# Sort pass of a four-layer graph network: one-hot rows from TensorE products over five PSUM banks and a ScalarE Relu, instead of VectorE compares

## The chip, the cores and the metric

The kernel runs on one core of a Trainium2 chip. The metric is the device time of one execution in microseconds (us), the median of several runs. A core has five engines with an instruction queue each: TensorE (PE, its weight loads are PEld), VectorE (DVE), ScalarE (ACT), GpSimd (POOL) and SyncE (SP), which here only issues DMAs. They meet through semaphores.

## The reference

Four graph layers run one after the other on 12,500 nodes with 16 features and 412,500 edges; each adds a residual and a layer norm. What matters for this change is only that each layer sums messages of edges by destination node:

```python
edge_index = jnp.stack([src, dst])
x = _layernorm(x + _L0_gnn_ref(x, src, dst, edge_type_8, ...))      # segment_sum of A[type] @ x[src] by dst, then a GRU cell
x = _layernorm(x + _L1_gnn_ref(x, edge_attr_16, ..., src, dst, 12500))  # weights from edge attributes
x = _layernorm(x + _L2_gnn_ref(x, ..., edge_index, edge_type_8))    # relational convolution, twice
x = _layernorm(x + _L3_gnn_ref(x, edge_index, ...))                 # sheaf layer, sums at both ends
```

Before the layers the kernel sorts the edges into tiles, so that each layer can gather and sum with matrix products against one-hot matrices. The change is inside this sort; the layers are not touched.

## The kernel before

**Blocks and quads.** Nodes lie in 98 blocks of 128. Four blocks are a quad; there are 25 quads. A block's edges are laid into 40 tiles (NT) of 128 slots by the source's group of 320 nodes, 39 groups, and one tile of self edges.

**The scatter.** A step takes 5 tiles (C) of edges for each of the 4 blocks of a quad and sends their records (attributes and four fields) to sorted places in memory. ACT makes keys and copies fields into a ring of 8 steps (`prepare`), SP loads attributes into the ring (`load_attrs`), DVE compares keys with group numbers (`find`, L824), PE counts (`count`), DVE works out each record's slot (`place`, L845 to L885) and POOL issues one indirect DMA per tile and block, 20 a step (L655). A ring slot is free again when POOL is through with the step that used it 8 steps earlier: POOL counts up `scattered` as it goes, and ACT, DVE and SP wait for it. A quad has about 7 steps; all steps with pads at the end are 176, so 3520 DMAs.

**The build.** Each engine's program does, per turn of its loop, the scatter steps of quad n+1 and then the four blocks of quad n, in program order (`one_quad`, then `build` on DVE, `turn` and `count_sources` on PE, `take_rows` on ACT, `move_blocks` on SP). For a block, SP loads the sorted records (`load_records`); DVE makes the codes of the records as f16 columns (L918, L919); PE turns each of the 40 columns of two fields into rows that are the same on all partitions (L767), ACT copies them from two PSUM banks to SBUF (L702, L706); DVE compares them with a number per partition and writes one-hot matrices in fp8: `sel_t` (L932) and the three windows of the code (L941, L943). PE turns `sel_t` back (L770), ACT stores it as `sel` (L711). DVE also splits 15 columns of source numbers into one-hots for a histogram (L908), and makes edge-type one-hots (L925). SP stores the block, 2568 KB to `stream` and 660 KB to `tail`. What is built has two buffers (`made`).

Of the kernel before, what the change touches and what calls it, by code (L numbers as in the profile page):

```python
# [17 lines left out]
F16, F8 = mybir.dt.float16, mybir.dt.float8e4  # L18
# [452 lines left out]
def sort_pass(nc, m, e, attr, rec, stream, tail):  # L471

    with ExitStack() as ctx:
# [22 lines left out]
        code = sb("code", [P, 2, 2, NT], F16)  # L496
        rows_code = sb("rows_code", [P, NT, P], F16)
        rows_dst = sb("rows_dst", [P, NT, P + 2], F16)
# [16 lines left out]
        ps_late_all = pb("ps_late", [P, 512])  # L515
        ps_late_sums = ps_late_all[:, 0:Q * (C + 1)].rearrange("p (q c) -> p q c", q=Q)
# [4 lines left out]
        hist = ps_hist[:, 0:BLOCKS]  # L521

        (keys_ready, fields_ready, idx_ready, scattered, hot_made, counted, taken, late_made, late_counted, step,
         rows_ready, rows_taken, codes_made, built, passed, sp_passed, base_made, ring_made, spill_made,
         dve_passed, pe_passed, act_passed, sel_t_made, codes_used, sources_taken, ends_made, ends_summed, hist_done) = (
# [4 lines left out]
                "act_passed", "sel_t_made", "codes_used", "sources_taken", "ends_made", "ends_summed", "hist_done"))  # L530
        landed = [m.dma_sem(f"sort_landed{k}") for k in range(2)]
        attr_in, rec_in, stored, wiped = (m.dma_sem(f"sort_{n}") for n in ("attr_in", "rec_in", "stored", "wiped"))
        LINKS = 14
        READY = 4 + 2 * C + Q
        ROW_GROUPS = NT // 4
        GROUPS_ALL = 3 * ROW_GROUPS
        THIRD = GROUPS // 3
# [26 lines left out]

        with nc.Block() as block:
            @block.sync
            def _(sp):
                rows = attr.rearrange("(t p) f -> p t f", p=P)

                def load_attrs(n):  # L570
                    i0, i1 = quad_range(sp, n)
                    t0 = first_tiles(sp, n)
                    with sp.Fori(i0, i1) as i:
                        sp.wait_ge(attr_in, i * (16 * Q))
                        sp.sem_inc(sp_passed, 1)
                        sp.wait_ge(scattered, i + 1)
                        sp.sem_inc(sp_passed, 1)
                        for q in range(Q):
                            sp.dma_start(ring[:, place_of(i), q, :, 0:D].squeeze(1),
                                         rows[:, tiles(t0[q] + local(i, i0) * C, C), :]).then_inc(attr_in, 16)  # L580

                def load_records(b, n, q):
# [6 lines left out]
                                 [bass.ds(n, 1), :, :, :].squeeze(0)).then_inc(rec_in, 16)  # L589

# [10 lines left out]
                def move_blocks(n, blocks):  # L601
# [17 lines left out]
                with sp.Fori(i0, i1) as i:  # L619
# [4 lines left out]
                    for q in range(Q):  # L624
                        sp.dma_start(ring[:, place_of(i), q, :, 0:D].squeeze(1), rows[:, 0:C, :]).then_inc(attr_in, 16)
# [38 lines left out]
            def _(act):  # L664
# [29 lines left out]

                def take_rows(b, h):
                    for n in range(GROUPS_ALL):
                        at = 4 * (n % ROW_GROUPS)
                        act.wait_ge(rows_ready, b * GROUPS_ALL + n + 1)
                        if n < ROW_GROUPS:
                            if n == 0:  # L700
                                act.wait_ge(sel_t_made, b)
                            nc.scalar.copy(rows_dst[:, at:at + 4, 0:P], ps_rows[:, n & 1, :, :]).then_inc(rows_taken, 1)  # L702
                        elif n < 2 * ROW_GROUPS:
                            if n == ROW_GROUPS:
                                act.wait_ge(codes_used, b)
                            nc.scalar.copy(rows_code[:, at:at + 4, :], ps_rows[:, n & 1, :, :]).then_inc(rows_taken, 1)  # L706
                        else:
                            if n == 2 * ROW_GROUPS:
                                act.wait_ge(stored, b * 32 + 32)
                            act.sem_inc(act_passed, 1)  # L710
                            nc.scalar.copy(hots(h)[:, ST_SEL + at * P:ST_SEL + (at + 4) * P].rearrange("p (k n) -> p k n", n=P),  # L711
                                           ps_rows[:, n & 1, :, :], saturate=False).then_inc(rows_taken, 1)

                prepare(0)
                with act.Fori(0, QUADS - 1) as n:
                    prepare(n + 1)
                    for q in range(Q):
                        take_rows(n * Q + q, q & 1)
                pads()
                for b in range((QUADS - 1) * Q, BLOCKS):  # L720
                    take_rows(b, b & 1)

            @block.tensor
            def _(pe):
# [23 lines left out]
                def one_quad(n):  # L748
                    i0, i1 = quad_range(pe, n)
                    count(i0 + n)  # L750
# [4 lines left out]
                def turn(b, h):  # L755
                    pe.wait_ge(codes_made, b + 1)
                    for n in range(GROUPS_ALL):
                        pe.wait_ge(rows_taken, b * GROUPS_ALL + n + 1)
                        if n == 2 * ROW_GROUPS:
                            pe.wait_ge(sel_t_made, b + 1)  # L760
                        if n >= 2 * ROW_GROUPS:
                            pe.sem_inc(pe_passed, 1)
                        for k in range(4):
                            j = 4 * (n % ROW_GROUPS) + k
                            if n < 2 * ROW_GROUPS:
                                what = 1 - n // ROW_GROUPS
                                last = mm(ps_rows[:, n & 1, k, :], code[:, h, what, j:j + 1].to_broadcast([P, P]),  # L767
                                          m.ident_h[:, :], start=True, stop=True)
                            else:
                                last = mm(ps_rows[:, n & 1, k, :], hots(h)[:, ST_SELT + j * P:ST_SELT + (j + 1) * P],  # L770
                                          m.ident_b[:, :], start=True, stop=True)
                        last.then_inc(rows_ready, 1)
# [7 lines left out]

                mm(hist, m.zeros[:, 0:P], m.zeros[:, 0:BLOCKS], start=True, stop=False, skip_group_check=True)
                pe.sem_inc(ends_summed, 2)
                one_quad(0)
                with pe.Fori(0, QUADS - 1) as n:
                    one_quad(n + 1)
                    for q in range(Q):
                        turn(n * Q + q, q & 1)
                        count_sources(n * Q + q, q & 1)
                for b in range((QUADS - 1) * Q, BLOCKS):
                    turn(b, b & 1)  # L790
# [5 lines left out]
            def _(dve):  # L796
# [12 lines left out]
                for q in range(Q):  # L809
                    v.tensor_scalar(key_bias[:, :, q], m.minus_first[:, 0:QUADS], 3.0 * NT, -float(q * P * NT), ALU.mult, ALU.add)\  # L810
                        .then_inc(ring_made, 1)
                dve.wait_ge(ring_made, READY)
# [98 lines left out]

                def build(b, h):
# [4 lines left out]
                    dve.wait_ge(rec_in, b * 16 + 16)  # L917
                    v.tensor_copy(code[:, h, 0, :], recb[:, h, :, D + 1:D + 2].squeeze(2))  # L918
                    v.tensor_scalar(code[:, h, 1, :], recb[:, h, :, D + 2:D + 3].squeeze(2), m.minus_first[:, bass.ds(b, 1)],  # L919
# [1541 lines left out]
```

## Time and profile before

| | us |
|---|---|
| median of 3 runs (15327.15 to 15352.2) | 15346.96 |
| the profiled execution's own time | 15360.92 |
| its span, first to last instruction | 15359.2 |
| PE, DVE, ACT, POOL busy in the span | 11670.1, 12429.2, 7641.6, 4794.6 |
| first and last indirect DMA of the scatter start at | 307.1, 5187.6 |

The scatter fills the stretch from 307 to 5188 us, a third of the execution; the blocks are built in the same stretch, and the last two after it. The layers follow. A busy share over the whole span says little about the sort, so its rows are read from windows inside it.

### The profile page before, as it was taken

Reading aid. Unit: us, or ns where it says so; the run is one execution under the profiler, and the core shown is the slowest. Engines: PE = TensorE matmul, PEld = TensorE weight load, DVE = VectorE, ACT = ScalarE, POOL = GpSimd, SP = SyncE. Lnnn points to the kernel's source line nnn. Section 1 sums busy time; section 2 is a strip of 40 time slices with the busy share of each in tenths; the row PEclk is TensorE's granted clock in tenths of the full one; section 3 lists DMA queues with packets and bytes.
Section 4 is the critical chain, followed back from the end, with each engine's and each line's share of the span. In section 5 each row is a group of like instructions: output and inputs, shape, how many; then the busy total and the mean of one; then the engine's idle time right before and its main releaser. Section 6 shows DMA issues by size and latency. Waiting matters only on the chain. (4 is left out here: it accounts for less than half of the span.)

```text
span 15359.2 us, 448340 instructions
## 1 busy us (share of the span) xinstructions
PE 11670.1 (76%) x153933; PEld 9024.8 (59%) x153934; DVE 12429.2 (81%) x20485; ACT 7641.6 (50%) x16914; POOL 4794.6 (31%) x4771
## 2 busy tenths in 40 slices
PE   1444444444444499789999979979969999999998
PEld 0233333333333366578888856656648888888886
DVE  4677777777777688778888878878869999999998
ACT  2333333334433366556666646656635555555554
POOL 1777777777777400011111100000001111111111
PEclk9555555555555699999999989999979999999999
DMA  8223333323333388622222258868853232322222
GB/s 229 73 84 91 91 92 92 91 84 91 92 92 92 114 228 228 186 104 107 104 105 110 104 169 236 235 194 235 235 121 85 84 85 83 85 82 82 83 83 70
DMA packets 1708076, 1893.32 MB, mean 123 GB/s; under 512 B 979785, under 2 KB 1415579, under 8 KB 1682683
## 3 DMA queue, kind: packets, MB, share of 16 engines
q1 hardware_dynamic: 1588957, 1851.74, 40.8%
q0 software_dynamic: 116864, 39.75, 1.7%
q14 instruction: 148, 1.21, 0.0%
q10 hardware_dynamic: 2078, 0.15, 0.0%
q8 instruction: 29, 0.48, 0.0%
HBM read 1443.55 MB, written 447.40 MB: 123 GB/s over the span
## 5 line engine op out<-in xcount | busy, mean ns | idle before, releaser
L655 POOL DMA_INDIRECT rec<-sort_ring,sort_idx x3520 | 3669.8, 1043 | 1515.0 <-issue 1405.2
L1299 DVE TENSOR_TENSOR e_full<-e_feats,e_masks 128x3840 bf16<-128x3840 bf16 x1179 | 2525.1, 2156 | 336.6 <-ACT e_feats L1257 275.1
L1212 PE MATMUL e_acc<-e_full,e_sel 128*128 128x384 bf16 (+1 forms) x11760 | 2120.9, 328 | 263.9 <-DVE e_full L1299 263.8
L1448 PE MATMUL e_acc<-e_outer,e_sel 128*128 128x272 f32 x7840 | 1895.9, 397 | 3.9 <-DVE e_outer L1543 3.9
L767 PE MATMUL sort_ps_rows<-ident_h,sort_code 128*128 128x128 f16 x7840 | 1067.5, 308 | 994.1 <-DVE sort_code L919 820.8
L1255 ACT CAST e_masks<-e_kind 128x1280 bf16<-128x1280 fp8e4 x1179 | 1482.6, 1258 | 619.1 <-DVE e_full L1299 574.3
L941 DVE TENSOR_SCALAR sort_made<-sort_rows_code,code_of 128x1664 fp8e4<-128x1664 f16 x882 | 1642.9, 1935 | 0.0
L1448 PEld LDWEIGHTS e_acc<-e_outer,e_sel 128*128 128x128 f32 x7840 | 1461.3, 190 | 279.2 <-issue 4.1
L1212 PEld LDWEIGHTS e_acc<-e_full,e_sel 128*128 128x128 fp8e4 x11760 | 1060.4, 97 | 926.1 <-issue 291.2
L767 PEld LDWEIGHTS sort_ps_rows<-ident_h,sort_code 128*128 128x128 f16 x7840 | 682.1, 132 | 1371.2 <-issue 754.9
L732 PE MATMUL sort_ps_count<-sort_hot,upper_b 128*128 x400 | 232.9, 582 | 1330.8 <-DVE sort_hot L824 1330.8
L1543 DVE TENSOR_TENSOR e_outer<-e_recb,e_feats 128x2720 f32<-128x2720 f32 x393 | 1173.2, 2985 | 0.5 <-issue 0.5
L1199 PEld LDWEIGHTS e_got<-own,e_hot 128*128 128x128 fp8e4 x34578 | 1037.8, 96 | 196.7 <-issue 81.9
L2018 ACT CAST sheaf_xt<-sheaf_ps_xt 102x512 bf16<-102x512 f32 x981 | 574.0, 585 | 1139.0 <-PE sheaf_ps_xt L2092 1121.5
L1199 PE MATMUL e_got<-own,e_hot 128*128 128x48 bf16 x34578 | 1063.9, 183 | 49.5 <-DMA e_hot<-stream 42.4
L702 ACT CAST sort_rows_dst<-sort_ps_rows 128x512 f16<-128x512 f32 x980 | 526.5, 586 | 1132.7 <-PE sort_ps_rows L767 1130.9
L2119 PE MATMUL sheaf_ps_v<-w3v,sheaf_hid 128*128 128x32 f32 x7840 | 1066.0, 281 | 0.6 <-ACT sheaf_hid L2023 0.6
L670 ACT ACTIVATE sort_keys<-key,sort_key_bias x800 | 173.0, 287 | 1749.6 <-POOLq L651 1357.6
L2119 PEld LDWEIGHTS sheaf_ps_v<-w3v,sheaf_hid 128*128 128x128 f32 x7840 | 982.8, 197 | 62.7 <-issue 6.9
L2143 PE MATMUL sheaf_by_src<-sheaf_msg,sheaf_hot_t 128*128 128x16 bf16 x33939 | 1007.3, 170 | 1.6 <-issue 1.6
L2143 PEld LDWEIGHTS sheaf_by_src<-sheaf_msg,sheaf_hot_t 128*128 128x128 bf16 x33939 | 971.3, 96 | 1.7 <-issue 1.7
L2023 ACT ACTIVATE sheaf_hid<-sheaf_ps_h,b 128x512 f32<-128x512 f32 x981 | 674.1, 687 | 536.1 <-PE sheaf_ps_h L2101 534.7
(451 smaller groups left out, 23061.9 us busy)
## 6 DMA issues: line engine op xcount, KB each, us to landing
e_hot<-stream SPq DMA_DIRECT2D x888, 480.0 KB, 3.8
stream<-sort_made SPq DMA_DIRECT2D x98, 2568.0 KB
e_sel<-stream SPq DMA_DIRECT2D x1176, 160.0 KB, 2.8
e_st<-stream SPq DMA_DIRECT2D x99, 1888.0 KB, 7.3
sheaf_gather<-stream SPq DMA_DIRECT2D x393, 384.0 KB, 3.1
e_hot<-stream SPq DMA_DIRECT2D x294, 448.0 KB, 3.5
tail<-sort_made SPq DMA_DIRECT2D x98, 660.0 KB
sheaf_by_dst<-tail SPq DMA_DIRECT2D x491, 128.0 KB, 3.0
```

The source lines that it names most:

```text
L655: nc.gpsimd.indirect_dma_start(out=rec[q], out_offset=bass.IndirectOffsetOnAxis(ap=idx[:, s, q, c:c + 1], axis=0), in_=ring[:, s, q, c, :] ...
L767: last = mm(ps_rows[:, n & 1, k, :], code[:, h, what, j:j + 1].to_broadcast([P, P]), m.ident_h[:, :], start=True, stop=True)
L941: v.tensor_scalar(hot3[:, js, k, :], rows_code[:, js, :], m.code_of[:, k:k + 1], None, ALU.is_equal, saturate=False)
L1199: last = mm(got[q & 1][:, n * 3 * D:(n + 1) * 3 * D], now[:, at * P:(at + 1) * P], rows, start=k == 0, stop=k == spread - 1)
L1212: last = mm(acc[h][:, 0:cols_all], now[:, n * P:(n + 1) * P], full[q & 1][:, n, :], start=j == 0, stop=j == NT - 1)
L1255: nc.scalar.copy(masks[q & 1][:, :, :, :], kinds.unsqueeze(3).to_broadcast([P, BATCH, TYPES, D]))
L1299: v.tensor_tensor(full[q & 1][:, :, 0:cols].rearrange("p j (t k f) -> p j t k f", t=TYPES, k=3), feats[q & 1][:, :, :, :].unsqueeze(2).to_ ...
L1448: last = mm(acc[h][:, 0:cols], sel[q & 1][:, n, :], outer[q & 1][:, n, :], start=j == 0, stop=j == NT - 1)
L1543: v.tensor_tensor(outer[q & 1][:, :, :].rearrange("p j (w f) -> p j w f", f=D), recb[h][:, js, 0:AW].unsqueeze(3).to_broadcast(shape), fea ...
L2023: nc.scalar.activation(hid[k][:, :], ps_h[:, :], ACT.Relu, bias=m.b1[:, 0:1]).then_inc(hid_ready, 1)
L2119: last = mm(ps_v[:, at:at + 2 * D], hid[s & 1][:, c * P:(c + 1) * P], m.w3v[:, :], start=False, stop=True, skip_group_check=True)
L2143: last = mm(src_sums((5 * j >> 1) + r), now_t[:, c, r * P:(r + 1) * P], parts[:, p, c, 1, :], start=False, stop=False, skip_group_check=True)
```

## The change

The one-hots of a block are now made from products. For a value x and a place p, the quantity 1 - (x - p)^2 is 1 where they are equal and 0 or less elsewhere (both are whole numbers), so Relu of it is the one-hot. Written out, it is a product of three rows (x^2 in two f16 parts, and x) with three lines that depend on p, plus a bias per partition.

- DVE (`columns`) makes the three columns of both fields, one block ahead; PE turns them (`turn_cols`, two products), ACT copies them to SBUF (`take_cols`), SP sends them to memory (`lines`, 120 partitions) and back as three partitions of 10240 values (`lay_rows`).
- PE (`spread`) multiplies three-row weights with 512 columns at a time, 40 products a block, into five PSUM banks: the two of before and three that the counting uses between times (`row_banks`). ACT takes each with one Relu and writes fp8 straight into `made` (41 a block), where before it copied 30 times.
- DVE no longer makes `sel_t` and the code one-hots (L932, L941, L943). It makes `sel` itself, in one TENSOR_TENSOR over 128x5120.
- PE's counting of the next quad waits until ACT has emptied the shared banks. The edge fields are kept as 16-bit integers instead of f32. Some constants are made once.

The diff, cut to its core (lines of the constants, of semaphore names and of renamed variables are left out):

```diff
...
+                def lay_rows(b, h):
+                    sp.wait_ge(cols_taken, b + 1)
+                    sp.wait_ge(rows_ready, b * GROUPS_ALL + GROUPS_ALL)
+                    sp.dma_start(lines[h].rearrange("r j w n -> (r j) w n"), cols_t[:, :, :]).then_inc(lines_out, 16)
+                    sp.wait_ge(lines_out, b * 16 + 16)
+                    sp.dma_start(rows[h][0:3, :, :, :], lines[h]).then_inc(rows_in[h], 16)
...
                     load_records(n * Q + 1, n, 1)
+                    lay_rows(n * Q, 0)
                     for q in range(blocks):
-                        store(n * Q + q, q & 1)
+                        if q + 1 < blocks:
+                            lay_rows(n * Q + q + 1, (q + 1) & 1)
                         if q + 2 < blocks:
                             load_records(n * Q + q + 2, n, q + 2)
+                        store(n * Q + q, q & 1)
...
                 def take_rows(b, h):
+                    act.wait_ge(stored, b * 32 + 32)
...
-                            nc.scalar.copy(rows_code[:, at:at + 4, :], ps_rows[:, n & 1, :, :]).then_inc(rows_taken, 1)
...
+                        nc.scalar.activation(out, row_bank(n)[:, 0:count, :], ACT.Relu, bias=window_bias[:, w:w + 1],
+                                             saturate=False).then_inc(rows_taken, 1)
...
-                                last = mm(ps_rows[:, n & 1, k, :], code[:, h, what, j:j + 1].to_broadcast([P, P]),
-                                          m.ident_h[:, :], start=True, stop=True)
...
+                        pe.wait_ge(rows_taken, b * GROUPS_ALL + max(n - len(row_banks) + 3, 2))
+                        mm(row_bank(n)[:, 0:count, :], window[:, w, :], rows[h][:, first:first + count, what, :],
+                           start=True, stop=True).then_inc(rows_ready, 1)
...
+                def columns(b, h):
+                    dve.wait_ge(rec_in, b * 16 + 16)
+                    dve.wait_ge(cols_turned, b + 1)
+                    x = cols[:, h, :, 2, :]
...
+                    v.tensor_tensor(cols[:, h, :, 0, :], x, x, ALU.mult)
+                    v.tensor_tensor(square[:, :, :], x, x, ALU.mult).then_inc(squares_made, 1)
...
                 def build(b, h):
...
-                    for js in (slice(0, NT - 1), slice(NT - 1, NT)):
-                        last = v.tensor_scalar(sel_t[:, js, :], rows_dst[:, js, 0:P], m.node[:, 0:1], None, ALU.is_equal,
-                                               saturate=False)
...
-                        for k in range(SPREAD):
-                            v.tensor_scalar(hot3[:, js, k, :], rows_code[:, js, :], m.code_of[:, k:k + 1], None, ALU.is_equal,
-                                            saturate=False)
...
+                    v.tensor_tensor(now[:, ST_SEL:ST_KIND].rearrange("p (j n) -> p j n", n=P),
+                                    m.iota_b[:, :].unsqueeze(1).to_broadcast([P, NT, P]),
+                                    cols[:, h, 1, 2, :].unsqueeze(2).to_broadcast([P, NT, P]), ALU.is_equal, saturate=False)\
+                        .then_inc(kinds_made, 1)
...
-            e.fields = edges.enter_context(nc.sbuf_tensor("fields", [P, TILES, 4], F32))
+            e.fields = edges.enter_context(nc.sbuf_tensor("fields", [P, TILES, 4], I16))
...
```

**VectorE, one block of the build.** Before, in the order of the queue (`own` is the room where the source one-hots lie):

```order
L919 TENSOR_SCALAR sort_code<-sort_recb,minus_first 128x40
...
L908 TENSOR_TENSOR own<-sort_sources,iota 128x1470
L908 TENSOR_TENSOR own<-sort_sources,iota 128x1920
...
L925 TENSOR_TENSOR sort_made<-iota,sort_recb 128x320
...
L932 TENSOR_SCALAR sort_made<-sort_rows_dst,node 128x4992
...
L941 TENSOR_SCALAR sort_made<-sort_rows_code,code_of 128x13x128 x3
...
L943 TENSOR_SCALAR sort_made<-sort_rows_code,code_of 128x128
```

and now (the source one-hots are L984, the edge types L1010; the first rows are those of `columns`):

```order
L993 TENSOR_SCALAR sort_cols<-sort_recb,minus_first 128x40
L996 TENSOR_TENSOR sort_cols<-sort_cols 128x2x40
L997 TENSOR_TENSOR sort_square<-sort_cols 128x80
L999 TENSOR_TENSOR sort_cols<-sort_square,sort_cols 128x2x40
...
L984 TENSOR_TENSOR own<-sort_sources,iota 128x1470
L984 TENSOR_TENSOR own<-sort_sources,iota 128x1920
...
L1009 COPY sort_made<-sort_recb 128x40
L1010 TENSOR_TENSOR sort_made<-iota,sort_recb 128x320
L1014 TENSOR_TENSOR sort_made<-iota_b,sort_cols 128x5120
```

The TENSOR_SCALARs over rows are gone, and one TENSOR_TENSOR of 5120 stands right behind the two source one-hots and the edge types.

**SyncE, the first blocks of a quad.** Now there stand, behind the two record loads of the quad, the round trips of the next two blocks, ahead of the first store:

```order
L607 DMA sort_recb<-rec 128x840
...
L616 DMA lines<-sort_cols_t 120x256
L617 REGISTER_ALU
L619 DMA sort_rows<-lines 3x10240
...
L628 DMA stream<-sort_made 128x10272
L629 ISA
L629 DMA tail<-sort_made 128x2640
```

Before, the store of the block followed the loads directly; the two L616 and L619 DMAs per block are new.

## Rows read from the trace of the kernel before

**Rows 1.** The page: span, and GpSimd and granted TensorE clock by slice, in tenths.
```profile
span 15359.2 us, 448340 instructions
...
POOL 1777777777777400011111100000001111111111
PEclk9555555555555699999999989999979999999999
```

**Rows 2.** GpSimd's groups from 400 to 5100: count, busy, mean ns, idle before.
```profile
L655 POOL DMA_INDIRECT rec<-sort_ring,sort_idx x3385 | 3533.5, 1044 | 1167.1 <-issue 1060.8 <-DMA rec<-sort_ring,sort_idx 100.5 <-DMA sort_ring<-in_attr 4.9
```

**Rows 3.** Who waited for whom from 400 to 5100: total us, times, longest.
```profile
ACT sort_keys L670 <- POOLq L651: 1318.5, 73, 27.5
...
DVE sort_hot L824 <- ACT sort_keys L670: 494.2, 34, 20.6
```

**Rows 4.** VectorE in time, source one-hots of one block: start, us.
```profile
1119.35 3.76 DVE L908 TENSOR_TENSOR own<-sort_sources,iota 128x1470 fp8e4<-128x1470 bf16 x2
...
1123.13 0.49 DVE L925 TENSOR_TENSOR sort_made<-iota,sort_recb 128x320 fp8e4<-128x320 f32 x1
```

**Rows 5.** GpSimd in the same microseconds: start, us, idle before.
```profile
1119.29 0.97 POOL L655 DMA_INDIRECT rec<-sort_ring,sort_idx  x1 [0.30 <-issue]
1120.57 1.31 POOL L655 DMA_INDIRECT rec<-sort_ring,sort_idx  x1 [0.31 <-issue]
1122.18 1.77 POOL L655 DMA_INDIRECT rec<-sort_ring,sort_idx  x1 [0.30 <-issue]
1124.25 0.97 POOL L655 DMA_INDIRECT rec<-sort_ring,sort_idx  x1 [0.30 <-issue]
```

**Rows 6.** VectorE's groups from 400 to 5100, shapes apart: busy, mean ns.
```profile
L941 DVE TENSOR_SCALAR sort_made<-sort_rows_code,code_of 128x1664 fp8e4<-128x1664 f16 x863 | 1607.5, 1935 | 0.0
L932 DVE TENSOR_SCALAR sort_made<-sort_rows_dst,node 128x4992 fp8e4<-128x4992 f16 x96 | 519.6, 5412 | 278.7 <-ACT sort_rows_dst L702 278.7
L908 DVE TENSOR_TENSOR own<-sort_sources,iota 128x1920 fp8e4<-128x1920 bf16 x96 | 206.5, 2151 | 0.0
...
L908 DVE TENSOR_TENSOR own<-sort_sources,iota 128x1470 fp8e4<-128x1470 bf16 x96 | 162.5, 1693 | 0.0
```

**Rows 7.** GpSimd's groups from 1102 to 1118, while VectorE runs L941 alone.
```profile
L655 POOL DMA_INDIRECT rec<-sort_ring,sort_idx x13 | 12.6, 967 | 4.0 <-issue 4.0
```

**Rows 8.** GpSimd in time at the source one-hots of a late block.
```profile
4875.90 2.05 POOL L655 DMA_INDIRECT rec<-sort_ring,sort_idx  x1 [0.30 <-issue]
4878.26 1.76 POOL L655 DMA_INDIRECT rec<-sort_ring,sort_idx  x1 [0.30 <-issue]
4880.32 0.97 POOL L655 DMA_INDIRECT rec<-sort_ring,sort_idx  x1 [0.30 <-issue]
```

**Rows 9.** VectorE in time around the end of a quad's steps: start, us, idle before.
```profile
1062.88 0.18 DVE L885 TENSOR_TENSOR sort_idx<-sort_whole,sort_over 128x20 f32 x1 [0.27 <-DVEq L884]
1081.82 0.99 DVE L824 TENSOR_TENSOR sort_hot<-sort_keys,sort_row 128x800 f32 x1 [18.76 <-ACT sort_keys L670]
```

**Rows 10.** ScalarE's groups, whole span: count, busy, mean ns, idle before.
```profile
L2023 ACT ACTIVATE sheaf_hid<-sheaf_ps_h,b 128x512 f32<-128x512 f32 x981 | 674.1, 687 | 536.1 <-PE sheaf_ps_h L2101 534.7
...
L711 ACT CAST sort_made<-sort_ps_rows 128x512 fp8e4<-128x512 f32 x980 | 526.6, 586 | 183.9 <-PE sort_ps_rows L770 183.9
```

**Rows 11.** TensorE's groups from 400 to 5100.
```profile
L732 PE MATMUL sort_ps_count<-sort_hot,upper_b 128*128 x376 | 219.0, 582 | 1264.0 <-DVE sort_hot L824 1264.0
```

**Rows 12.** The page's DMA issues: KB each, us to landing.
```profile
e_sel<-stream SPq DMA_DIRECT2D x1176, 160.0 KB, 2.8
```

**Rows 13.** VectorE in time behind the scatter: the last two blocks and the stage's end.
```profile
5167.14 0.20 DVE L918 CAST sort_code<-sort_recb 128x40 f16<-128x40 f32 x1 [62.24 <-DMA sort_recb<-rec]
...
5229.01 0.24 DVE L980 TENSOR_TENSOR deg<-deg,sort_ps_hist 128x98 f32<-128x98 f32 x1
...
5241.02 1.69 DVE L1587 MEMSET x<- 128x1960 f32 x1 [11.78 <-PEq L147]
```

More of the change, by code:

```diff
@@ L624, in _ @@
                     for q in range(Q):
[L625 removed]
+                        sp.dma_start(ring[:, place_of(i), q, :, 0:D].squeeze(1), edges[:, 0:C, :]).then_inc(attr_in, 16)
                 move_blocks(QUADS - 1, BLOCKS - (QUADS - 1) * Q)
@@ L696, in take_rows @@
                     for n in range(GROUPS_ALL):
[L697 to L705, printed above, removed]
-                            nc.scalar.copy(rows_code[:, at:at + 4, :], ps_rows[:, n & 1, :, :]).then_inc(rows_taken, 1)
-                        else:
[L708 to L712, printed above, removed]
+                        w, first, count = tiles_of(n)
@@ new lines, in take_rows @@
+                        act.wait_ge(rows_ready, b * GROUPS_ALL + (n + 1 + 2 * GROUPS_ALL))
+                        act.sem_inc(act_passed, 1)
+                        if n < SEL_T and first + count == NT:
+                            nc.scalar.activation(now[:, (HOTS - 1) * P:HOTS * P], row_bank(n)[:, count - 1, :], ACT.Relu,
+                                                 bias=window_bias[:, w:w + 1], saturate=False)
+                            count -= 1
+                        if n < SEL_T:
+                            out = by_window[:, first:first + count, w, :]
+                        else:
+                            at = ST_SELT + first * P
+                            out = now[:, at:at + WIDE * P].rearrange("p (k n) -> p k n", n=P)
@@ L753, in one_quad, with turn_cols, spread @@
                         count_late(i)
-                def turn(b, h):
+                def turn_cols(b, h):
                     pe.wait_ge(codes_made, b + 1)
-                    for n in range(GROUPS_ALL):
[L758 to L766, printed above, removed]
-                                last = mm(ps_rows[:, n & 1, k, :], code[:, h, what, j:j + 1].to_broadcast([P, P]),
-                                          m.ident_h[:, :], start=True, stop=True)
[L769 to L772, printed above, removed]
+                    pe.wait_ge(cols_taken, b)
+                    for what in range(2):
+                        last = mm(ps_cols[:, what, :], cols[:, h, what, :, :].rearrange("p r j -> p (r j)"), m.ident_h[:, :],
+                                  start=True, stop=True, skip_group_check=True)
+                    last.then_inc(cols_turned, 1)
+                def spread(b, h, turns):
+                    pe.wait_ge(rows_in[h], turns * 16 + 16)
+                    pe.sem_inc(pe_passed, 1)
+                    for n in range(GROUPS_ALL):
+                        w, first, count = tiles_of(n)
+                        what = int(w >= SPREAD)
+                        pe.wait_ge(rows_taken, b * GROUPS_ALL + max(n - len(row_banks) + 3, 2))
+                        mm(row_bank(n)[:, 0:count, :], window[:, w, :], rows[h][:, first:first + count, what, :],
+                           start=True, stop=True).then_inc(rows_ready, 1)
                 def count_sources(b, h):
@@ L2400, in gnn_kernel @@
     rec = [dram(f"rec{q}", (TRASH + SPARE * P, RW)) for q in range(Q)]
+    lines = [dram(f"lines{h}", (3, NT, 2, P), F16) for h in range(2)]
     stream = dram("stream", (BLOCKS, P, ST_CODE // 2), BF16)
```

137 lines of the change are left out of this document (99 added, 38 removed).

## The prediction

> **What bounds the kernel now.** I read the slices of the page first: GpSimd is busy in the first fourteen slices only [rows 1]. That is the scatter, and the change lies wholly in this stretch; what it is worth is read there. The group of the indirect DMAs says how full GpSimd is: 3385 of them start in the 4700 us from 400 to 5100, one every 1.39 us, and each is busy for 1.044 us on average [rows 2]. An undisturbed one takes 0.97 us, with 0.30 us ahead of the next [rows 5], so 1.27 us. GpSimd therefore has work at all times; of 4700 us, 3385 x 1.27 = 4299 is its bare pace, 3385 x 0.077 = 261 is DMAs that took longer than 0.967, and about 140 is other gaps, 100.5 of them waits for the landing of its own DMAs. The reader is to see in the waits that the others wait for it, not it for them: ScalarE waited 1318.5 us for GpSimd to free ring slots before it made keys, and VectorE 494.2 us for these keys [rows 3]. In one quad this is the 18.76 us ahead of the compare at 1081.82, after which VectorE makes the last slots and builds four blocks [rows 9]. VectorE, ScalarE and TensorE are thus not the bound of the sort; a block's build could be longer by 18.76 / 4 = 4.7 us before VectorE lost its slack, and a shorter build by itself gives longer waits for GpSimd and nothing else, until the last two blocks.
>
> **What sets GpSimd's own pace** is then the question. The 261 us have a pattern. While VectorE makes the source one-hots, two TENSOR_TENSORs, from 1119.35 to 1123.11 [rows 4], GpSimd's DMAs take 1.31 and 1.77 us, and the ones ahead and behind 0.97 [rows 5]. The second TENSOR_TENSOR takes 2.15 us [rows 6], so the first gives way to it at 1120.96. The DMA that began at 1120.57 ends at 1121.88, 0.92 us after that; the one that began at 1122.18 ends at 1123.95, 0.84 us after the second is over. Each did nearly its whole 0.97 us of work after the TENSOR_TENSOR in which it began: it stands still until that instruction ends. At a late block the two lose 2.05 + 1.76 - 2 x 0.97 = 1.87 us [rows 8]. The compares of before do no such harm: through sixteen microseconds of L941 alone, thirteen DMAs take 967 ns on average [rows 7]. Those have one tensor as input, the source one-hots two.
>
> **The change, part by part.**
>
> *Removed:* nine L941 and two L932 instructions a block, some 22 us of VectorE [rows 6]. They cost GpSimd nothing [rows 7] and VectorE was waiting for GpSimd: worth 0 inside the scatter.
>
> *Added, `sel` in one TENSOR_TENSOR of 5120 elements* with two tensors in SBUF. Its length: from 1470 to 1920 elements the source one-hots go from 1693 to 2151 ns [rows 6], 1.02 ns an element, so 2151 + 3200 x 1.02 = 5.42 us. It stands directly behind the edge types. Put into the block of rows 4 and 5, it begins at about 1123.53 (the edge types end at 1123.62, and neighbours overlap by 0.09) and ends at 1128.95; the DMA that began at 1124.25 would end at 1128.95 + 0.84 = 1129.79 instead of 1125.22, a loss of 4.57 us. If a wait shifts the instruction against the DMAs, a DMA begins on average 0.64 into it, and the loss is 5.42 + 0.84 - 0.97 - 0.64 = 4.65. I take 4.6. Of 98 blocks, 96 are built while GpSimd scatters the next quad: 96 x 4.6 = +442 us. No engine hides it, since GpSimd is the bound and these are its own microseconds. The longest wait that I build on is one of 2.15 us; should a DMA be held no longer than the most seen, about 1.1 us in these rows, it would be 96 x 1.1 = +106, and that is the lower end.
>
> The Trainium skill speaks to this in "SBUF — State Buffer", section "Who interferes with whom". It says that a VectorE instruction with two SBUF inputs holds a read interface shared with GpSimd for the whole instruction, against a GpSimd instruction that reads SBUF; but it also infers that tensor_tensor does not stall descriptor generation, which would need the write interface only. By the first the sum is mine, by the second it is 0; rows 5 and 8 are against the second here, as an indirect DMA was held both times.
>
> *Added, three TENSOR_TENSORs of 80 elements in `columns`,* of perhaps 0.2 us each. One of them catches a DMA about one time in six, and then for half its length: 96 x 3 x 0.02 = +6; if always in full, +58.
>
> *Moved to ScalarE and TensorE.* 40 Relus of 512 and one of 128. No row has this Relu into fp8; the nearest are a copy of the same shape into fp8, 586 ns, and an activation with a bias into f32, 687 ns [rows 10]. Neighbours overlap by 0.1, so 20 to 28 us a block, 24 taken. With the waits of before, 0.19 a copy [rows 10], it would be 40 x 0.88 = 35. A product of 512 columns is nearest to the counting's 480 columns, 582 ns at the granted 0.5 of full speed, 1.2 GHz [rows 1, 11]: 23 us a block at most, beside ScalarE. Does this become the bound? When VectorE turns to the build, about seven steps lie ready for GpSimd, 7 x 20 x 1.39 = 194 us, and 18 more with the losses above. ScalarE needs the round trip, four blocks and the first keys of the next quad: 9 + 4 x 24 + 10 = 115 us, at 35 a block 159. So GpSimd is fed in both cases. The cover is gone at about 48 us a block.
>
> *The round trip:* two DMAs of 60 KB, by the row for 160 KB 2.8 us each [rows 12], and about 3.4 us of VectorE, TensorE and ScalarE around them, 9 us for the first block of a quad; for the others it runs beside the previous block's 24 us. The first is hidden by the same 194 us. SyncE now issues the next block's trip ahead of a store; the store waits for ScalarE anyway, and it must land within the next block's 24 us, where two blocks of before were 31 us apart [rows 13].
>
> *The end behind the scatter* is not hidden. Before, the last two blocks took 5229.0 - 5167.1 = 62 us [rows 13]; now 9 + 2 x 24 = 57, from 49 to 65 at the ends: -5. Some 17 small VectorE instructions for constants ahead of the first step, 0.2 us each: +3. The landing waits, 100.5 us [rows 2], may shrink as DMAs stand further apart: between -100 and 0, taken as -10. The 16-bit fields change the input of copies on ScalarE, which waits for GpSimd: 0.
>
> **Sum.** 442 + 6 - 5 + 3 - 10 = +436 us on the profiled execution's 15360.9: 15797. The runs' median is 14 us lower, so I predict **15783 us**, 2.8% slower.
>
> **Rivals.**
>
> *The new TENSOR_TENSOR runs at twice the pace.* The Trainium skill's "VectorE: DVE Perf Modes", section "The perf-mode tier table", has tensor_tensor on bf16 at twice the speed of f32, and both inputs are 16-bit now. As a mechanism here: 0.19 us fixed and half of 5.22, 2.80 us; the loss is 4.65 - 2.61 = 2.04, in all 96 x 2.04 = 196 instead of 442, so 15537. Against it: the output is fp8, and L941 with f16 in and fp8 out takes 1935 ns for 1664 elements, 1.16 ns each and no faster than the 1.02 of the source one-hots [rows 6]. Chance 7%.
>
> *GpSimd isn't held by it,* because only the f32 input of the source one-hots does the harm, or by the second rule above. Then only the end counts: 15347 - 5 + 3 - 10 = 15335, no change that can be told. It decides if the DMAs beside L1014 take 0.97 us. Against it stand rows 5 and 8. Chance 6%.
>
> *The landing waits go* as well, and GpSimd isn't held: stores no longer start beside the DMAs of a new block. 15347 - 2 - 100 = 15245, faster. It needs both. Chance 3%.
>
> *ScalarE becomes the bound* and starves GpSimd: from 48 us a block on, twice the 24 that I take. At 52, 4 x 4 us for each of 24 quads: 15783 + 384 = 16167. What speaks for it is 40 handshakes a block; against it, that five banks let TensorE run ahead. Chance 5%.
>
> **How the numbers follow.** My forecast has 79%, with a range of its own of 15680 to 15850: 4.57 and 4.65 a block hardly differ, the small TENSOR_TENSORs can add 52 and the landing waits take 90. The whole range reaches down to the half-length rival, 15530, and up to 15860. A measurement of this kernel can tell about 0.2%, 31 us, from no change: faster 3%, same 6%, slower 91%.
>
> **What would show it.** Beside L1014 one DMA of about 5.5 us per block, 96 of them; GpSimd's mean in the scatter at 1044 + 96 x 4600 / 3385 = 1175 ns; the last indirect DMA near 5620 instead of 5187.6; L1014 at 5.4 us; ScalarE's waits for GpSimd longer, not shorter; 41 Relus at 0.59 to 0.69 us. I am wrong if DMAs beside L1014 take 0.97, if L1014 is 2.8 us long, or if GpSimd has gaps of tens of microseconds between quads.

## The result, and the profile after

The changed kernel takes **15766.56 us** (median of 8 runs, 15755.95 to 15837.52) against 15338.5 us (8 runs, 15321.78 to 15352.2) for the one before on the same chip: 1.029 times as long, 95% interval 1.0274 to 1.0305. 15783 was forecast. The profiled execution took 15826.34 us, 60 us above its own median, so its stretches say where the time went and the medians say how much.

The page's slices answer to [rows 1]: GpSimd's scatter reaches into a fifteenth slice, where it had ended in the fourteenth.

```profile
span 15824.6 us, 437306 instructions
...
POOL 1777777777777720001111100000001111111111
PEclk8555555555555579989999989999989999999998
```

The group of the scatter's DMAs over the whole span, of the kernel before and of the changed one (busy time, mean of one, idle time ahead of them and what ended it):

```profile
L655 POOL DMA_INDIRECT rec<-sort_ring,sort_idx x3520 | 3669.8, 1043 | 1515.0 <-issue 1405.2 <-DMA rec<-sort_ring,sort_idx 104.0 <-DMA sort_ring<-in_attr 4.9
```

```profile
L688 POOL DMA_INDIRECT rec<-sort_ring,sort_idx x3520 | 4100.7, 1165 | 1541.8 <-issue 1410.2 <-DMA rec<-sort_ring,sort_idx 126.7 <-DMA sort_ring<-in_attr 4.9
```

The same 3520 DMAs are busy 430.9 us longer and stand idle 26.8 us longer, of which 22.7 are waits for landings. The sum, 457.7, is by how much later the last one ends. This pair of numbers, busy and idle, is the measure for all experiments below; undisturbed, 3520 x 0.966 = 3400 us would be busy.

Where the busy time grew is seen in one block. VectorE, from the source one-hots on (start, us):

```profile
1163.14 3.79 DVE L984 TENSOR_TENSOR own<-sort_sources,iota 128x1470 fp8e4<-128x1470 bf16 x2 [0.18 <-DVE sort_sources L1005]
...
1167.37 5.48 DVE L1014 TENSOR_TENSOR sort_made<-iota_b,sort_cols 128x5120 fp8e4<-128x5120 bf16 x1
```

GpSimd in the same microseconds, where [rows 5] stood before:

```profile
1163.14 0.97 POOL L688 DMA_INDIRECT rec<-sort_ring,sort_idx  x1 [0.30 <-issue]
1164.41 1.29 POOL L688 DMA_INDIRECT rec<-sort_ring,sort_idx  x1 [0.30 <-issue]
1166.01 1.77 POOL L688 DMA_INDIRECT rec<-sort_ring,sort_idx  x1 [0.30 <-issue]
1168.08 5.61 POOL L688 DMA_INDIRECT rec<-sort_ring,sort_idx  x1 [0.30 <-issue]
1173.99 0.97 POOL L688 DMA_INDIRECT rec<-sort_ring,sort_idx  x1 [0.30 <-issue]
```

The DMA that began at 1168.08, 0.71 us into L1014, ends at 1173.69. L1014 ends at 1172.85; the DMA did 0.84 us of work after that. Over the whole trace 98 DMAs are held by an L1014, one in each block, and lose 455 us together, 4.64 each; that alone covers the 431. Beside the source one-hots the loss is what it was, 168 us.

The others now wait more for GpSimd, not less. Who waited for whom from 400 to 5500 (total us, times, longest), to [rows 3], which end at 5100:

```profile
DVE sort_hot L900 <- ACT sort_keys L703: 2103.1, 121, 38.7
ACT sort_keys L703 <- POOLq L684: 1910.3, 94, 26.9
```

### The profile page after: what moved, and what is told of

Same layout as the page of the kernel before. It is cut to its first block and busy times, and to the rows that moved or that the text cites. A ratio compares the mean times of both kernels' runs of the same rounds, so it can differ in the third digit from the quotient of the medians.

```text
span 15824.6 us, 437306 instructions
## 1 busy us (share of the span) xinstructions
PE 12228.5 (77%) x146289; PEld 8434.6 (53%) x146290; DVE 10820.5 (68%) x19718; ACT 8373.3 (53%) x18090; POOL 5217.9 (33%) x4771
## 5 line engine op out<-in xcount | busy, mean ns | idle before, releaser
L688 POOL DMA_INDIRECT rec<-sort_ring,sort_idx x3520 | 4100.7, 1165 | 1541.8 <-issue 1410.2
L900 DVE TENSOR_TENSOR sort_hot<-sort_keys,sort_row 128x800 f32 x200 | 200.4, 1003 | 2222.1 <-ACT sort_keys L703 2132.0
L751 ACT ACTIVATE sort_made<-sort_ps_count,sort_window_bias 128x512 fp8e4<-128x512 f32 (+1 forms) x2352 | 1551.7, 836 | 0.0
L817 PE MATMUL sort_ps_count<-sort_rows,sort_window 3*128 3x512 f16 (+1 forms) x2352 | 1285.5, 600 | 12.5
L751 ACT ACTIVATE sort_made<-sort_ps_rows,sort_window_bias 128x512 fp8e4<-128x512 f32 x1568 | 1100.9, 829 | 156.0 <-PE sort_ps_rows L817 156.0
L778 PEld LDWEIGHTS sort_ps_count<-sort_hot,upper_b 128*128 128x128 bf16 x400 | 51.6, 129 | 2002.1 <-issue 2002.1
L817 PE MATMUL sort_ps_rows<-sort_rows,sort_window 3*128 3x512 f16 x1568 | 897.9, 607 | 209.0 <-DMA sort_rows<-lines 134.6
```

Of the source, the lines that this page charges most:

```text
L688: nc.gpsimd.indirect_dma_start(out=rec[q], out_offset=bass.IndirectOffsetOnAxis(ap=idx[:, s, q, c:c + 1], axis=0), in_=ring[:, s, q, c, :] ...
L751: nc.scalar.activation(out, row_bank(n)[:, 0:count, :], ACT.Relu, bias=window_bias[:, w:w + 1], saturate=False).then_inc(rows_taken, 1)
L817: mm(row_bank(n)[:, 0:count, :], window[:, w, :], rows[h][:, first:first + count, what, :], start=True, stop=True).then_inc(rows_ready, 1)
```

## The experiments

Every kernel ran in at least four runs beside the kernel before on the same chip: E1 to E4 on one chip, E5 and E6 on a second, E7 and E8 on a third, E9 on a fourth. The kernel before had medians of 15348 to 15363 us there, so kernels from different chips are compared by their ratios. Busy, idle and landings are of the group of the 3520 DMAs as above, in the one profiled execution; the sort's end is the start of the MEMSET of x behind it.

| kernel | median us | ratio to before, 95% | busy | idle | landings | sort's end |
|---|---|---|---|---|---|---|
| before | 15338.5 | | 3669.8 | 1515.0 | 104.0 | 5241.0 |
| after | 15766.56 | 1.0274 to 1.0305 | 4100.7 | 1541.8 | 126.7 | 5683.8 |
| E1 after, `sel` from PSUM | 15354.39 | 0.9987 to 1.0013 | 3645.4 | 1555.7 | 140.4 | 5252.1 |
| E4 before, with the product alone | 15744.2 | 1.0237 to 1.0275 | 4114.2 | 1444.5 | 48.5 | 5614.9 |
| E5 after, product in five | 15573.79 | 1.0127 to 1.0166 | 3873.3 | 1550.1 | 138.9 | 5468.4 |
| E3 before, sources from PSUM | 15270.11 | 0.9928 to 0.9965 | 3508.2 | 1577.2 | 166.2 | 5142.4 |
| E2 after, all three from PSUM | 15229.12 | 0.9887 to 0.9934 | 3485.0 | 1558.7 | 176.4 | 5098.1 |
| E6 = E2 with stores in pieces | 15084.81 | 0.9817 to 0.9881 | 3493.5 | 1438.5 | 38.4 | 4988.7 |
| E7 before, stores in pieces | 15236.93 | 0.9899 to 0.9955 | 3646.9 | 1437.4 | 30.4 | 5143.5 |
| E8 after, stores in pieces | 15721.42 | 1.0197 to 1.025 | 4104.8 | 1457.6 | 31.3 | 5606.9 |
| E9 = E2, stores cut by partitions | 15241.33 | 0.992 to 0.9969 | 3497.0 | 1587.5 | 194.4 | 5150.1 |

**E1: the same product with one input in PSUM.** The row of place numbers is copied once a quad into a part of a PSUM bank that the counting has finished with, and L1014 reads it there. Length, output and position stay.

```diff
+                    dve.wait_ge(counted, i1 + n + 3)
+                    v.tensor_copy(ps_iota, m.iota[:, :]).then_inc(iota_made, 1)
...
                     v.tensor_tensor(now[:, ST_SEL:ST_KIND].rearrange("p (j n) -> p j n", n=P),
-                                    m.iota_b[:, :].unsqueeze(1).to_broadcast([P, NT, P]),
+                                    ps_iota.unsqueeze(1).to_broadcast([P, NT, P]),
```

> The changed kernel, with one input of the 5120-element TENSOR_TENSOR (the line of 128 numbers) read from PSUM instead of SBUF; length and place of the instruction stay the same. Theory (a VectorE instruction with two SBUF inputs holds GpSimd's DMAs until it ends): the 455 us that DMAs lose beside it go to 0, GpSimd's mean DMA falls from 1165 to about 1040 ns, and the time to about 15766 - 440 = 15325 us, 15300 to 15360, which is the kernel before again, as the 22 us of VectorE taken off each block are worth nothing. Rival 1 (the round trips through memory, the 40 Relus or the shared PSUM banks slow the scatter): it stays near 15766. Rival 2 (any long fp8-writing instruction of VectorE does the harm): it stays near 15766.

Measured 15354.39. VectorE's product, and GpSimd beside it (L1019 is the former L1014):

```profile
1145.83 5.49 DVE L1019 TENSOR_TENSOR sort_made<-sort_ps_count,sort_cols 128x5120 fp8e4<-128x5120 f32 x1
```

```profile
1146.55 0.97 POOL L690 DMA_INDIRECT rec<-sort_ring,sort_idx  x1 [0.30 <-issue]
1147.82 0.96 POOL L690 DMA_INDIRECT rec<-sort_ring,sort_idx  x1 [0.30 <-issue]
1149.09 0.97 POOL L690 DMA_INDIRECT rec<-sort_ring,sort_idx  x1 [0.31 <-issue]
1150.36 0.97 POOL L690 DMA_INDIRECT rec<-sort_ring,sort_idx  x1 [0.30 <-issue]
1151.63 0.96 POOL L690 DMA_INDIRECT rec<-sort_ring,sort_idx  x1 [0.30 <-issue]
```

An instruction as long as before, in the same place, and no DMA is held: busy falls by 455.3 us and the whole loss is gone. It is the second input in SBUF that holds GpSimd. (Here the input's type changed with its place, from bf16 to f32; E3 below changes the place alone, f32 in both, and the hold goes there too.) The rest of the change (rows through memory, Relus, three shared banks) is worth nothing that this measurement can tell.

**E4: the product alone, on the kernel before.** It was added behind the edge types; all old compares stayed (`sel` is written twice).

```diff
                                     recb[:, h, :, D + 3:D + 4].to_broadcast([P, NT, TYPES]), ALU.is_equal, saturate=False)
+                    v.tensor_tensor(now[:, ST_SEL:ST_KIND].rearrange("p (j n) -> p j n", n=P),
+                                    m.iota_b[:, :].unsqueeze(1).to_broadcast([P, NT, P]),
+                                    code[:, h, 1, :].unsqueeze(2).to_broadcast([P, NT, P]), ALU.is_equal, saturate=False)
```

> The kernel before, with nothing of the change but the same 5120-element TENSOR_TENSOR with two SBUF inputs, put behind the edge types (what it writes is written again later by ScalarE, with the same values). Theory: 96 blocks x 4.6 us on GpSimd and 2 x 5.4 behind the scatter: 15338 + 442 + 11 = 15791 us, 15750 to 15830; about as slow as the changed kernel. Rival (the other parts of the change did it): 15338 + 11 = 15350 us.

Measured 15744.2, 6 us below the expected range: busy grew by 444.4 us, as the theory says, but idle fell by 70.5, so only 373.9 reached the sort's end. SyncE and GpSimd in one block show what gave it back:

```profile
1165.21 0.35 SPq L598 DMA_DIRECT2D stream<-sort_made  x1
```

```profile
1170.37 5.61 POOL L655 DMA_INDIRECT rec<-sort_ring,sort_idx  x1 [0.30 <-issue]
1176.28 0.97 POOL L655 DMA_INDIRECT rec<-sort_ring,sort_idx  x1 [0.30 <-issue]
```

Here the next block's product runs from 1169.65 to 1175.13, 4 to 10 us after the store's issue; 73 of the 98 products start 4 or 5 us after one. GpSimd's gaps beside its usual 0.30 us begin mostly 5 to 11 us after a store's issue (113 of 139 us in the kernel before within 14 us, read from every gap and every store of the trace). A DMA that is held then would mostly have waited anyway. In the changed kernel 24 of 98 products start 1 to 3 us ahead of a store, 24 start 10 or 11 us behind one, and the rest 10 us or more ahead; they are over before the waits begin, or come after them, and cover little: E1, where L1014 holds nothing, has 140.4 us of landings and the changed kernel 126.7.

**E5: the product cut in five,** both inputs still in SBUF.

```diff
+                    for j in range(0, NT, 8):
+                        last = v.tensor_tensor(sel[:, j:j + 8, :], m.iota_b[:, :].unsqueeze(1).to_broadcast([P, 8, P]),
+                                               cols[:, h, 1, 2, j:j + 8].unsqueeze(2).to_broadcast([P, 8, P]), ALU.is_equal,
```

> The changed kernel with the product of the addends' columns (L1014) written as five TENSOR_TENSORs of 1024 elements, still with both inputs in SBUF. Theory (an indirect DMA is held until the instruction that runs at its start ends, and the next one slips in between two instructions): an instruction of about 1.1 us can hold a DMA for 1.1 us at most, less about 0.4 us of it in the mean by where the DMA starts, and the whole row of five meets about as many DMAs as fit between them, so that a block loses about 2.4 us instead of 4.65: 96 times 2.2 less, about 15550 (15500 to 15600), with part of it taken back if the waits for landings grow as they did in the other runs. Rival (what is lost is a share of the time in which VectorE works on two SBUF inputs, however it is cut): unchanged, about 15766.

Measured 15573.79. Five products run from 1125.64 on, 5.77 us in all; GpSimd beside them:

```profile
1126.36 1.35 POOL L688 DMA_INDIRECT rec<-sort_ring,sort_idx  x1 [0.30 <-issue]
1128.01 1.96 POOL L688 DMA_INDIRECT rec<-sort_ring,sort_idx  x1 [0.30 <-issue]
1130.27 1.97 POOL L688 DMA_INDIRECT rec<-sort_ring,sort_idx  x1 [0.30 <-issue]
1132.55 0.97 POOL L688 DMA_INDIRECT rec<-sort_ring,sort_idx  x1 [0.30 <-issue]
```

Three DMAs are held for a short time where one was held for a long one, and lose 0.38 + 0.99 + 1.00 = 2.37 us. Against E1, where none is held, busy is 227.9 us longer, 2.33 for each of 98 blocks. A DMA is held to the end of the instruction in which it starts, not for a share of the time that two inputs are read.

**E3 and E2: the older compares from PSUM too.** E3 is the kernel before with the source one-hots and the edge types reading the PSUM copy; E2 is E1 with these as well. The edit in both:

```diff
-                                               m.iota[:, 0:w].unsqueeze(1).to_broadcast(shape), ALU.is_equal, saturate=False)
+                                               ps_iota[:, 0:w].unsqueeze(1).to_broadcast(shape), ALU.is_equal, saturate=False)
```

> The kernel before, with the line of numbers for the two source one-hots and the edge types read from PSUM. Theory: the 168 us that DMAs lose beside the source one-hots are saved: 15338 - 165 = 15173 us, 15150 to 15200, and every DMA beside them takes 0.97 us. Rival (GpSimd is held for another reason, the bf16 or f32 SBUF input alone): 15338 us.

> The changed kernel, with all three big compares of a block (source one-hots, edge types, sel) reading the line of numbers from PSUM. Theory: 15325 - 165 = 15160 us, 15130 to 15200; GpSimd's mean DMA near 0.99 us, what is left being the compares and products of the scatter steps. Rival (the change's other parts cost the scatter something): well above the kernel before with the same edit to its source one-hots.

Measured 15270.11 and 15229.12: both beat the kernel before, and both fall short of what was expected. In E3 the 168 us that DMAs lost beside the source one-hots are gone (busy fell by 161.6 us, as other DMAs lost 6 more), but idle grew by 62.2, exactly the growth of the landings (104.0 to 166.2). The undisturbed pace of GpSimd has a second brake, which the held DMAs had partly covered. E2's rival, that the other parts of the change cost the scatter something, would have put E2 above E3; it lies 41 us below on the same chip. The two intervals just overlap, so a small gain from those parts is likely, but not shown.

**E6 and E9: what the landings wait for.** In E2, SyncE issues a block's store, and 7 us later GpSimd begins a wait of 2.16 us, of which 0.30 is its usual distance:

```profile
987.96 0.33 SPq L630 DMA_DIRECT2D stream<-sort_made  x1
988.48 0.33 SPq L631 DMA_DIRECT2D tail<-sort_made  x1
```

```profile
994.15 0.96 POOL L690 DMA_INDIRECT rec<-sort_ring,sort_idx  x1 [0.30 <-issue]
997.28 1.32 POOL L690 DMA_INDIRECT rec<-sort_ring,sort_idx  x1 [2.16 <-DMA rec<-sort_ring,sort_idx]
```

E6 cuts the store into short rows: eight DMAs of 2568 bytes a partition instead of one of 20544, and two for the tail. E9 issues as many DMAs, each with 16 partitions and the whole 20544 bytes.

```diff
-                    sp.dma_start(stream[bass.ds(b, 1), :, :].squeeze(0), made[:, h, 0:ST_CODE // 2]).then_inc(stored, 16)
+                            sp.dma_start(to[bass.ds(b, 1), :, k * piece:(k + 1) * piece].squeeze(0),
+                                         made[:, h, first + k * piece:first + (k + 1) * piece]).then_inc(stored, 16)
```

> The kernel in which all three large compares read one input from PSUM, with each block's two stores cut into smaller ones: eight of 2568 bytes a partition for the rows and two for the tail. Theory (what GpSimd still waits for within 14 us of a store's issue, 151 of 179 us, is the landing of its own small transfers behind the large packets of the store): smaller packets let the small ones in sooner, the gaps fall to about 50 to 80 us and the time to about 15130. Rival (the waits come from the sum of the bytes or from the number of transfers in flight, whatever the packets' size): gaps stay near 180 us and the time near 15229; or, if the extra descriptors cost more than they give, above it.

> As the run with stores in pieces on top of all compares from PSUM, but the eight pieces of a block's rows are cut by partitions: 16 partitions each, 20544 bytes a partition in one packet as in the uncut store; SyncE issues as many DMAs, at the same spacing. Theory (it is the packets' size that small transfers wait behind): gaps stay near 180 us and the time near 15229. Rival (it is the spacing of the eight issues, or the smaller DMA, whatever the packet): gaps fall to about 60 us and the time to about 15085.

Measured 15084.81 for E6 and 15241.33 for E9. The page's packet counts and GpSimd's group of E6:

```profile
DMA packets 1834814, 1905.59 MB, mean 127 GB/s; under 512 B 994093, under 2 KB 1441647, under 8 KB 1821647
...
L693 POOL DMA_INDIRECT rec<-sort_ring,sort_idx x3520 | 3493.5, 992 | 1438.5 <-issue 1394.6
```

and of E9, the group with all releasers:

```profile
DMA packets 1734462, 1905.59 MB, mean 125 GB/s; under 512 B 994093, under 2 KB 1441647, under 8 KB 1708751
```

```profile
L693 POOL DMA_INDIRECT rec<-sort_ring,sort_idx x3520 | 3497.0, 993 | 1587.5 <-issue 1386.7 <-DMA rec<-sort_ring,sort_idx 194.4 <-DMA sort_ring<-in_attr 5.8
```

Packets of 8 KB or more are 1834814 - 1821647 = 13167 in E6 and 1734462 - 1708751 = 25711 in E9. The difference, 12544, is 98 blocks x 128 partitions, the store. Where these packets are gone the landings take 38.4 us, where they remain 194.4. The bytes and the number of DMAs are the same in both. The spacing was not, though it was meant to be: E9's eight were issued over some 12 us, E6's over 6. Nor was the time of a packet: by the packets of the traces from 307 to 5000 us, one of 20544 bytes took 0.80 us on average in E2 and 1.71 in E9, one of 2568 bytes 0.11 in E6. So it is shown that more and smaller DMAs do not help while the packets stay long, and that short packets do. That the scatter's small transfers wait behind the store's long packets is the reading that fits; whether size alone decides, with spacing and time of a packet held equal, was not tried.

The Trainium skill has a rule for it in "DMA: Bandwidth & Descriptors", section "Queues, rings and completion order": a DMA engine takes turns between the queues it has work for and finishes a whole packet of one before it goes to the next. A packet there is a bundle of descriptors, typically some 9 to 17; that it is the packet which the profile counts, here one row of a partition, no run shows. In direction the two runs agree, with 38.4 us of landings behind packets of 2568 bytes and 194.4 behind 20544.

**E7 and E8: the pieces alone,** the same edit on the kernel before and on the changed one.

> The kernel before, with nothing changed but the cut of each block's two stores into eight pieces of 2568 bytes a partition and two of the tail. Theory (GpSimd's waits within 14 us of a store, 113 of its 139 us of gaps, are for small transfers behind the store's large packets): gaps fall to about 45 to 60 us and the time by about 85, to about 15262 (15240 to 15290); the 168 us beside the source one-hots stay. Rival (in the run with all compares from PSUM it was only their absence that let the pieces help): 15347, unchanged.

> The changed kernel with the same cut of the stores, all compares still from SBUF. Theory (the two losses have separate causes): gaps 163 to about 55 us, the excess of the DMAs stays near 703 us, the time falls by about 105 to about 15660 (15640 to 15690), and the 5120-element product still costs about 400 us against the kernel before with the same cut. Rival (what the waits no longer take, the held DMAs take, as the two covered each other where the product stood at the store): 15766, unchanged.

Measured 15236.93 and 15721.42. On the kernel before the gain was a little more than expected, 116 us; idle fell by 77.6. On the changed kernel idle fell by 84.2 and busy stayed within 4.1 us, as the theory has it; the median fell by only 45 us and lies 31 above the expected range, while the ratios to before (1.029 and 1.0224) put the fall at 0.66%, 101 us. Between E7 and E8 stand 484 us: with the landings out of the way the change costs at least what it cost with them. The two brakes are separate, and cover each other only where they coincide, as in E4 and, for the source one-hots, in the kernel before (E3).

## Why the prediction came out as it did

The mechanism on which the sum rests held; of the small terms two were mis-sized, one of them with the wrong sign, and one effect was not foreseen.

**The held DMA, forecast 96 x 4.6 = 442.** Measured 4.64 us for one in each block, 5.6 us long where 5.5 was said, and E1, E4 and E5 show from three sides that this is the loss. All 98 blocks lost it, but the last two on pad steps that no block waits for: the scatter's last DMAs ran while the last two blocks were already being built. So 96 x 4.64 = 445 count. The last DMA began at 5645.3 where 5620 was forecast; the two held ones that the sum leaves out are 9 us of that. VectorE and GpSimd at this end, to [rows 13]:

```profile
5612.59 0.20 DVE L992 TENSOR_SCALAR sort_cols<-sort_recb 128x40 f16<-128x40 f32 x1 [131.76 <-DMA sort_recb<-rec]
...
5632.28 5.48 DVE L1014 TENSOR_TENSOR sort_made<-iota_b,sort_cols 128x5120 fp8e4<-128x5120 bf16 x1
...
5669.05 0.26 DVE L1059 TENSOR_TENSOR deg<-deg,sort_ps_hist 128x98 f32<-128x98 f32 x1 [29.61 <-PE sort_ps_hist L847]
5683.80 1.69 DVE L1666 MEMSET x<- 128x1960 f32 x1 [14.49 <-PEq L147]
```

```profile
5632.99 5.60 POOL L688 DMA_INDIRECT rec<-sort_ring,sort_idx  x1 [0.30 <-issue]
...
5645.26 0.97 POOL L688 DMA_INDIRECT rec<-sort_ring,sort_idx  x1 [0.30 <-issue]
```

**The length of L1014, forecast 5.42 from two shorter ones.** Its group, and the source one-hots unchanged, to [rows 6]:

```profile
L1014 DVE TENSOR_TENSOR sort_made<-iota_b,sort_cols 128x5120 fp8e4<-128x5120 bf16 x96 | 526.6, 5485 | 0.0
...
L984 DVE TENSOR_TENSOR own<-sort_sources,iota 128x1920 fp8e4<-128x1920 bf16 x96 | 206.5, 2151 | 0.0
...
L984 DVE TENSOR_TENSOR own<-sort_sources,iota 128x1470 fp8e4<-128x1470 bf16 x96 | 162.9, 1696 | 17.1 <-DVE sort_sources L1005 17.1
```

5.485 us, so the rival of twice the pace fell with it.

**That GpSimd is held at all** was the dispute with the rival at 15335. The Trainium skill's "SBUF — State Buffer", section "Who interferes with whom", says that a VectorE instruction with at most one input in SBUF leaves GpSimd alone, outside the modes that use two ports, and that one with two contends with a GpSimd instruction that reads SBUF. E1 agrees: 15354 against 15767 us. The Trainium skill's inference, in the same section, that tensor_tensor does not stall descriptor generation is not what happened here: an indirect DMA was held 98 times.

**Small terms.** The end behind the scatter, forecast 57 us, took 5669.05 - 5612.59 = 56.5. The constants, forecast +3, moved the first DMA from 307.11 to 310.19. The three products of `columns`, forecast +6, cost nothing: no DMA lengthened by 60 ns or more stands beside them alone. Beside VectorE's instructions in the scatter's steps GpSimd's DMAs lost some 74 us instead of 98, which was not foreseen and is why busy grew by 431 us and not by 455; its cause was not looked for.

**The landings, forecast -10 with a range of -100 to 0, came out at +22.7.** This is the step that failed: I took it that DMAs that stand further apart would wait less. Among the runs with uncut stores E4 is the only one where they did, since there the held DMA falls on the wait; E6 to E9 tie the wait to the store's packets, which the change left as they were. The growth can be split by the single traces of E2 and E3. With no DMA held, the landings are 166.2 us in the kernel before (E3) and 176.4 in the changed one (E2), 10.2 more. The holds take off 62.2 of them before (166.2 - 104.0) and 49.7 after (176.4 - 126.7), 12.5 less. Together these are the 22.7; which part of the change shifted them was not tried.

**ScalarE, forecast 24 us a block and no bound.** A block's stores are 24 us apart (1178.34 and 1202.33), so the pace was right, and ScalarE's waits for GpSimd grew from the 1318.5 of [rows 3] to 1910.3. But the rows do not show 0.59 to 0.69 us for one Relu:

```profile
L751 ACT ACTIVATE sort_made<-sort_ps_count,sort_window_bias 128x512 fp8e4<-128x512 f32 x2006 | 1360.4, 850 | 0.0
...
L751 ACT ACTIVATE sort_made<-sort_ps_rows,sort_window_bias 128x512 fp8e4<-128x512 f32 x1530 | 1073.9, 829 | 151.4 <-PE sort_ps_rows L817 151.4
```

One is recorded as 0.83 to 0.85 us, but five follow each other in 2.85, so one takes 0.57 of ScalarE's time. So the pace was right, and the duration that I said would be recorded was not. TensorE's products of 512 columns took 607 and 610 ns by their groups, where 582 was the bound drawn from 480 columns; they run beside the Relus.

**The sum.** At the sort's end the profiled executions differ by 5683.8 - 5241.0 = 442.8 us; 436 was forecast. That it came this close is partly luck: the landings lie 33 us above their term, and against that the scatter's steps gave 24 us and `columns` did not take its 6. Behind it the layers took 10140.8 instead of 10118.2 us though nothing in them changed. Over all kernels here this remainder lies between 10072 and 10141; the four with the most store DMAs have 10072 to 10084. Whether that is chance or a benefit of the store's shape was not tried.

## What to carry to other kernels

Before replacing a VectorE compare of a tensor with a number by one of two tensors, look at whether GpSimd issues DMAs in that stretch: with both inputs in SBUF each such DMA stood here until the instruction ended. Put one input in PSUM, or cut the instruction short. And where small transfers share the chip with large stores, look at the packet: packets of 2.5 KB instead of 20 KB made the kernel before 0.7% faster by themselves, and together with all compares from PSUM the changed one 1.5% faster than the kernel before (15084.81 us, the fastest here). The kernel before was not run with both remedies, so how much of the 1.5% is the change's own is open.

## What the runs showed of the hardware that was not expected

- An input read from PSUM as f32 cost VectorE nothing over one from SBUF as bf16: 5482 ns for 5120 elements against 5485.
- VectorE was not slowed by the DMAs that it stopped: in [rows 6] and after, the second source one-hot takes 2151 ns, and 2147 in E2 where it holds nobody. It does wait, for a moment, when both begin together. VectorE and GpSimd in the changed kernel, where a DMA begins 0.02 us behind the start of L1014:

```profile
4834.83 5.54 DVE L1014 TENSOR_TENSOR sort_made<-iota_b,sort_cols 128x5120 fp8e4<-128x5120 bf16 x1
```

```profile
4834.85 0.96 POOL L688 DMA_INDIRECT rec<-sort_ring,sort_idx  x1 [0.30 <-issue]
4836.12 5.09 POOL L688 DMA_INDIRECT rec<-sort_ring,sort_idx  x1 [0.30 <-issue]
```

That DMA is not held, the next one is, and L1014 is 60 ns longer than its median. In this trace twelve L1014s and source one-hots are 27 to 60 ns over their medians, each with a DMA that began within 22 ns of its start and was not held. In E2, with one input in PSUM, DMAs began as near and no such instruction is over 12 ns longer.

- Recorded durations of a row of Relus grow while their pace does not. ScalarE in one block, two or three Relus a row (start, us of the row):

```profile
1160.64 1.34 ACT L751 ACTIVATE sort_made<-sort_ps_rows,sort_window_bias 128x512 fp8e4<-128x512 f32 x2
...
1163.49 1.38 ACT L751 ACTIVATE sort_made<-sort_ps_rows,sort_window_bias 128x512 fp8e4<-128x512 f32 x2
...
1171.82 1.51 ACT L751 ACTIVATE sort_made<-sort_ps_rows,sort_window_bias 128x512 fp8e4<-128x512 f32 x2
...
1174.67 1.55 ACT L751 ACTIVATE sort_made<-sort_ps_rows,sort_window_bias 128x512 fp8e4<-128x512 f32 x2
```

In both pairs of rows five Relus take 2.85 us from start to start, while a pair grows from 1.34 to 1.55 us: the last one's record from 0.77 to 0.98, at a start-to-start distance of 0.57.
